# Second chunk of step 10 in its own PSUM banks, and two pairs of products moved, in a two-layer gated-attention and expert kernel

## The diff under test

The second chunk of step 10 (w = 21) has `gate` and `up` in banks 4 and 5. The split of step 11's weights is placed before the chain of the gates: ScalarE's part before `gate_rows`, GpSimd's (now a step of its own, `w_low`) after `gate_scan`, with a wait for `em_in` there. The first `gate` and `up` of step 11 stand alone before the weave with the cells, and the first `gate` and `up` of step 14 are the last products inside it. Chunk 28 uses Tanh instead of Silu. `cell_normalise` gets one more wait of VectorE on its own operations.

```diff
@@ -85,6 +85,11 @@
     return 2 * (u % 2) if u < 24 else 4
 
 
+def hidden_banks(w):
+
+    return (4, 5) if w == 21 else (0, 1)
+
+
 def cell_bank(w):
 
     return (4, 5) if w < 16 else (w % 3, 3 + w % 3)
@@ -94,7 +99,8 @@
 
 
 SILU_STEPS = (3, 4, 5, 6, 7, 8, 14, 15)
-tanh_steps = lambda w: sum(v // 2 not in SILU_STEPS for v in range(w + 1))
+direct_silu = lambda w: w // 2 in SILU_STEPS and w != 28
+tanh_steps = lambda w: sum(not direct_silu(v) for v in range(w + 1))
 
 
 PE_WORK = dict(gate=1, up=1, out=1, score=1, values=1, cell_score=1, cell_values=1, gate_up=1, down=1)
@@ -165,7 +171,7 @@
 
         now = st("gate", 2 * k) + st("up", 2 * k)
         if k + 1 in SPLIT_STEPS:
-            now += st("w_split", k + 1)
+            now += st("w_split", k + 1) + st("w_low", k + 1)
         if k:
             now += st("out", 2 * k - 2)
         if mx is not None and mx < 12:
@@ -223,11 +229,14 @@
 
     first = prepare(0)
     plan += expert(8, 6) + weave(expert(9, 7), first[:3] + [[]] + first[3:5])
-    plan += st("q_high", 1) + st("gate_rows", 0) + st("gate", 20) + st("q_split", 0, 1) + st("out", 18) + st("gate_scan", 0) + st("up", 20)
+    plan += st("q_high", 1) + st("w_split", 11) + st("gate_rows", 0) + st("gate", 20) + st("q_split", 0, 1) + st("out", 18)
+    plan += st("gate_scan", 0) + st("w_low", 11) + st("up", 20)
     plan += st("accumulate", 18) + st("gate_decay", 0) + st("gate", 21) + st("gate_split", 0) + st("up", 21)
-    plan += st("gate_place", 0) + st("out", 19) + st("w_split", 11) + st("accumulate", 19)
-    plan += weave(expert(11, 8) + expert(12, 9) + expert(13, 10), flat([cells(g) for g in range(4)]) + cells_end(3))
-    plan += weave(expert(14, 11) + expert(15, 12), finish(0))
+    plan += st("gate_place", 0) + st("out", 19) + st("accumulate", 19)
+    now, late = expert(11, 8), expert(14, 11)
+    plan += now[:2]
+    plan += weave(now[2:] + expert(12, 9) + expert(13, 10) + late[:2], flat([cells(g) for g in range(4)]) + cells_end(3))
+    plan += weave(late[2:] + expert(15, 12), finish(0))
     plan += st("out", 30, 31) + st("warm", 0) + st("quantise", 0) + st("accumulate", 30, 31)
 
 
@@ -710,9 +719,11 @@
                 if i > 2:
                     mx_round(i)
 
-            def w_split(k):
+            def w_low(k):
 
                 gp.wait_ge(s["w_high_ready"], k - SPLIT_STEPS[0] + 1)
+                if k == 11:
+                    gp.wait_ge(s["em_in"], 1)
                 raw = wexp[:, k % WR, 0:2, :, :].rearrange("p j c d -> p (j c d)").rearrange("p (q o) -> p q o", o=P)
                 low = wexp_r[:, k % WR, 0:2, :, :].rearrange("p j c d -> p (j c d)").rearrange("p (q o) -> p q o", o=P)
                 gp.tensor_tensor(low, raw, w_high[k % 2].bitcast(F32), ALU.subtract).then_inc(s["w_low_ready"], 1)
@@ -742,7 +753,7 @@
                 seq.wait()
                 gp.tensor_tensor(heads, heads, decay.unsqueeze(2).broadcast_to([P, H, HD]), ALU.mult).then_inc(s["keys_ready"], 1)
 
-            steps = dict(w_split=w_split, x_split=x_split, mx_grids=mx_grids, q_split=q_split, state=state, quantise=quantise)
+            steps = dict(w_low=w_low, x_split=x_split, mx_grids=mx_grids, q_split=q_split, state=state, quantise=quantise)
             for name, i in plan:
                 if name in steps:
                     steps[name](i)
@@ -913,17 +924,18 @@
                                       start=(k == 0), stop=(k == KC - 1))
                 m.then_inc(s["logits_done"], 1)
 
-            def half_hidden(w, bk, reader, count, done):
+            def half_hidden(w, j, reader, count, done):
                 k, m = w // 2, w % 2
                 n = k // (NE + 1)
+                bk = hidden_banks(w)[j]
                 claim(bk, reader, count)
                 for kk in range(KC):
-                    weight = wexp[:, k % WR, bk, kk, P * m:P * m + P]
+                    weight = wexp[:, k % WR, j, kk, P * m:P * m + P]
                     if k not in SPLIT_STEPS:
                         terms = [(weight, xnT[:, kk, HALF * n:HALF * n + HALF])]
                     else:
-                        high = w_high[k % 2][:, 4 * bk + 2 * kk + m, :]
-                        low = wexp_r[:, k % WR, bk, kk, P * m:P * m + P]
+                        high = w_high[k % 2][:, 4 * j + 2 * kk + m, :]
+                        low = wexp_r[:, k % WR, j, kk, P * m:P * m + P]
                         terms = [(high, x_high[:, kk, :]), (high, x_low[:, kk, :]), (low, x_high[:, kk, :])]
                     for q, (lhs, rhs) in enumerate(terms):
                         mm = pe.matmul(bank[:, bk, :], lhs, rhs, start=(kk == 0 and q == 0),
@@ -939,7 +951,7 @@
                 if k in SPLIT_STEPS:
                     pe.wait_ge(s["w_low_ready"], k - SPLIT_STEPS[0] + 1)
                     pe.wait_ge(s["x_low_ready"], 1)
-                half_hidden(w, 0, *(("sigmoid_done", w + 1) if k in SILU_STEPS else ("silu_ready", tanh_steps(w))), "a_done")
+                half_hidden(w, 0, *(("sigmoid_done", w + 1) if direct_silu(w) else ("silu_ready", tanh_steps(w))), "a_done")
 
             def up(w):
                 half_hidden(w, 1, "h_ready", w + 1, "b_done")
@@ -1214,8 +1226,8 @@
                 act.wait_ge(s["a_done"], w + 1)
                 if w >= 2:
                     act.wait_ge(s["h_ready"], w - 1)
-                direct = w // 2 in SILU_STEPS
-                act.activation(silu_sb[:, w % 2, :], bank[:, 0, :], ACT.Silu if direct else ACT.Tanh, scale=1.0 if direct else 0.5).then_inc(s["sigmoid_done"], 1)
+                direct = direct_silu(w)
+                act.activation(silu_sb[:, w % 2, :], bank[:, hidden_banks(w)[0], :], ACT.Silu if direct else ACT.Tanh, scale=1.0 if direct else 0.5).then_inc(s["sigmoid_done"], 1)
 
             def mx_turn(i):
                 act.wait_ge(s["mx_turned"], i + 1)
@@ -1525,15 +1537,15 @@
                 k, m = w // 2, w % 2
 
                 v.wait_ge(s["sigmoid_done"], w + 1)
-                direct = k in SILU_STEPS
+                direct = direct_silu(w)
                 if not direct:
-                    v.scalar_tensor_tensor(silu_sb[:, w % 2, :], silu_sb[:, w % 2, :], 1.0, bank[:, 0, :], ALU.add,
+                    v.scalar_tensor_tensor(silu_sb[:, w % 2, :], silu_sb[:, w % 2, :], 1.0, bank[:, hidden_banks(w)[0], :], ALU.add,
                                            ALU.mult).then_inc(s["silu_ready"], 1)
                     v.wait_ge(s["silu_ready"], tanh_steps(w))
                 v.wait_ge(s["b_done"], w + 1)
                 if k >= 2 and m == 0:
                     v.wait_ge(s["o_done"], 2 * (k - 1))
-                v.scalar_tensor_tensor(hid[k % 2][m], silu_sb[:, w % 2, :], 2.0 if direct else 1.0, bank[:, 1, :], ALU.mult,
+                v.scalar_tensor_tensor(hid[k % 2][m], silu_sb[:, w % 2, :], 2.0 if direct else 1.0, bank[:, hidden_banks(w)[1], :], ALU.mult,
                                        ALU.mult).then_inc(s["h_ready"], 1)
 
             def accumulate(o):
@@ -1683,6 +1695,7 @@
                 row = 32 * (b % 2) + HC * c
                 r2 = lambda q: rsum[:, q, :].rearrange("p (t h) -> p t h", t=2)
                 of_group = lambda q: hstat[:, q, n, :].rearrange("p (t h) -> p t h", h=H)[:, 2 * (b % 2):2 * (b % 2) + 2, HC * c:HC * c + HC]
+                seq.wait()
                 seq.add(v.scalar_tensor_tensor(r2(0), t[:, :, :, HD], -1.0, geT[:, n, 0:2, row:row + HC], ALU.mult, ALU.max))
                 dst = tok[:, 2 * b:2 * b + 2, P * c:P * c + P].rearrange("p t (h v) -> p t h v", v=HD)
                 seq.add(v.tensor_tensor(dst, t[:, :, :, 0:HD], lsc[:, P * c:P * c + P].rearrange("p (h v) -> p h v", v=HD).unsqueeze(1)
```

## The computation

```python
def _expert_ffn(x, w1, wg, w2):
    return jax.nn.silu(x @ w1) * (x @ wg) @ w2
...
output = _expert_ffn(x, Ws1, Wsg, Ws2)
for e in range(NUM_ROUTED):
    w_e = jnp.sum(topk_probas * (topk_idxs == e), axis=-1)
    output = output + _expert_ffn(x, W1[e], Wg[e], W2[e]) * w_e[..., None]
...
# layer 1, the cell: batches of 128 steps, 16 heads of width 16
fg_mat = log_f_cum - jnp.transpose(log_f_cum, (0, 1, 3, 2))
log_D = jnp.where(ltr, fg_mat[:, :, 1:, 1:], -jnp.inf) + jnp.transpose(ig, (0, 1, 3, 2))
D = jnp.exp(log_D - max_log_D)
C = jnp.einsum('bhsd,bhtd->bhst', qh, kh) / jnp.sqrt(dh) * D
normalizer = jnp.maximum(jnp.abs(C.sum(-1, keepdims=True)), jnp.exp(-max_log_D))
h = jnp.einsum('bhst,bhtd->bhsd', C / (normalizer + EPS), vh)
```

## Where the time went without the edit

| | |
|---|---|
| median of 3 runs | 444.5 us (442.64 to 454.96) |
| profiled execution's own time | 442.02 us |
| its span | 440.3 us |
| TensorE busy | 394.8 us (90%) |
| VectorE busy | 333.6 us (76%) |
| ScalarE busy | 155.8 us (35%) |
| GpSimd busy | 139.6 us (32%) |
| mean granted TensorE clock | 0.973 |

### One profiled run, no edit

How to read it: one execution, slowest core, us unless ns; L and a number is a source line. 1 busy time by engine, 2 the same in 40 slices (tenths; PEclk the granted TensorE clock), 3 DMA queues, 4 the chain that set the end, 5 groups by cost and what they waited for, 6 DMA issues and landing times. The chain is left out here.

```text
span 440.3 us, 6890 instructions
## 1 busy us (share of the span) xinstructions
PE 394.8 (90%) x2416; PEld 246.0 (56%) x2416; DVE 333.6 (76%) x841; ACT 155.8 (35%) x235; POOL 139.6 (32%) x160
## 2 busy tenths in 40 slices
PE   6899878999999999999979999998979789776875
PEld 2476546645556656666557677764634267542443
DVE  3488638987957679498896758689795965799895
ACT  3456534524412112512443333331126264340331
POOL 4008960058704403534432524034012130011330
PEclk9999999999999999999978999999899899989898
DMA  8820010013132221404978730980001970000001
GB/s 272 250 90 1 2 33 1 2 45 112 38 96 95 72 71 49 141 2 149 222 188 134 124 98 6 185 122 0 1 0 37 131 98 2 2 1 12 25 13 48
DMA packets 33714, 32.69 MB, mean 74 GB/s; under 512 B 3876, under 2 KB 32784, under 8 KB 33680
## 3 DMA queue, kind: packets, MB, share of 16 engines
q1 hardware_dynamic: 31088, 28.99, 29.4%
q0 software_dynamic: 992, 1.68, 1.2%
q10 hardware_dynamic: 1600, 1.57, 1.1%
HBM read 28.04 MB, written 4.19 MB: 73 GB/s over the span
## 5 line engine op out<-in xcount | busy, mean ns | idle before, releaser
L929 PE MATMUL bank<-xnT,wexp 128*128 128x512 f32 x192 | 88.5, 599 | 0.0
L929 PEld LDWEIGHTS bank<-xnT,wexp 128*128 128x128 f32 x192 | 35.9, 192 | 35.7 <-issue 34.7
L955 PE MATMUL bank<-wexp,wT 128*128 128x256 f32 x192 | 51.2, 391 | 2.2 <-DVE x L1547 2.1
L1218 ACT ACTIVATE silu_sb<-bank 128x512 f32<-128x512 f32 x32 | 19.1, 597 | 84.1 <-PE bank L929 84.1
L610 POOL TENSOR_TENSOR mx_grid<-parts,bl 128x1024 bf16<-128x1024 fp8e4 x9 | 17.2, 1910 | 88.1 <-DVE parts L1746 88.1
L595 POOL TENSOR_TENSOR mxraw<-mxraw,mx_grid 128x512 f32<-128x512 f32 x12 | 15.3, 1274 | 91.3 <-DVE mx_grid L1581 91.3
L1414 DVE TENSOR_SCALAR probs<-probs,hi 128x512 f32<-128x512 f32 x64 | 35.3, 603 | 11.8 <-ACT probs L1168 11.7
L1168 ACT ACTIVATE probs<-bank 128x1024 f32<-128x1024 f32 x32 | 32.2, 1025 | 31.2 <-PE bank L841 31.2
L955 PEld LDWEIGHTS bank<-wexp,wT 128*128 128x128 f32 x192 | 35.9, 195 | 12.5 <-issue 8.6
L841 PE MATMUL bank<-qrep,krep 32*128 32x256 f32 x256 | 33.9, 393 | 1.4 <-issue 1.0
L841 PEld LDWEIGHTS bank<-qrep,krep 32*128 32x128 f32 x256 | 22.8, 184 | 12.6 <-issue 10.9
(11 more groups left out here) (276 smaller groups left out, 793.6 us busy)
## 6 DMA issues: line engine op xcount, KB each, us to landing
wexp<-in_L_ffn_W SPq DMA_DIRECT2D x28, 256.0 KB, 4.1
krep<-part_dram SPq DMA_DIRECT2D x32, 128.0 KB, 5.5
qrep<-part_dram SPq DMA_DIRECT2D x32, 128.0 KB, 5.2
wexp<-in_L_ffn_Wg SPq DMA_DIRECT2D x14, 256.0 KB, 4.4
part_dram<-parts POOLq DMA_DIRECT2D x4, 384.0 KB, 3.0
part_dram<-parts SPq DMA_DIRECT2D x4, 384.0 KB, 4.2
x<-in_x ACTq DMA_DIRECT2D x2, 512.0 KB, 7.8
ctx<-in_ctx SPq DMA_DIRECT2D x2, 512.0 KB, 7.3
```

The source lines that it names most:

```text
L929: mm = pe.matmul(bank[:, bk, :], lhs, rhs, start=(kk == 0 and q == 0), stop=(kk == KC - 1 and q == len(terms) - 1))
L955: mm = pe.matmul(bank[:, 2 + pair, D * t:D * t + D], hid[k % 2][m][:, col:col + P], wexp[:, k % WR, 2, m, :], start=(m == 0), stop=(m == 1))
L1218: act.activation(silu_sb[:, w % 2, :], bank[:, 0, :], ACT.Silu if direct else ACT.Tanh, scale=1.0 if direct else 0.5).then_inc(s["sigmoid_ ...
```

## Measured

Change in run time: +0.66%.

| | before | after |
|---|---|---|
| median, 20 runs each | 444.44 us | 447.67 us |
| range | 439.89 to 454.96 | 443.13 to 459.33 |
| ratio to before | | 1.0066, 95% interval 1.0036 to 1.0096 |
| profiled execution's own time | 442.02 us | 443.13 us |
| its span | 440.3 us | 441.3 us |

The kernel became a little slower. The profiled execution after is the shortest of its 20, so its trace tells where time went, and not the whole difference of the medians.

The account below looks back on a forecast made before the run. TensorE's order of work, held by one small chain, was taken to set the time where the change acts. Of 4.3 us gained, 3.5 reach the end: from some 443.5 us to 440.0 us, range 436.5 to 444.0.

Parts of the forecast that it names:

- The removed wait: Step 10's second gate product, bank 0: the 3.29 us wait and 2.50 us after-effect, 5.8 us together, would go.
- Not all of it reaches the cells: First cell exponent, after VectorE's six copies: from 236.60 to near 235.3 us; with products done earlier, 4.3 us ahead.
- GpSimd's split of step 11's weights, moved up, comes before its product is due: GpSimd ahead of step 11: the split, moved up, comes before its product is due; no size given.
- The end stage is VectorE's, so step 14's move gives nothing: After step 14's first products, which only change places: VectorE busy 9.79 of 10 us from 300 to 310, TensorE 7.87.
- The other side: First cell score: query stack lands no earlier, TensorE idles, its clock falls for the dense cell stretch; time 446 us.

Follow-up runs that it names:

- all four experiments: Changed kernel with second state's keys before step 13's split (0.9909); also step 12's split behind the copies (0.9889); step 14's products back (1.033); both moves back (1.0014).

## Looking back

### Why the prediction was wrong

**The outcome and its cause.** Forecast were 440.0 us, in a range of 436.5 to 444.0, and a gain of 3.5 us from a kernel before put at 443.5 us; measured were 447.67 us, a ratio of 1.0066, and 444.44 us before. So the base was 0.9 us too low, and the rest of the miss is the sign of the gain. The main cause is an exchange of two steps in GpSimd's in-order queue, which the prediction did not look at: by moving two products out of the weave, the low part of step 13's weights came ahead of the keys of the second cell state. These keys then waited for ScalarE's high part and for a split of 2.34 us, and TensorE waited 4.08 us for them, with the granted clock at 0.83 of full speed in that stretch. With only these two steps exchanged again the ratio to the kernel before was 0.9909 (0.9867 to 0.9952; by the medians of all executions 443.48 against 445.04 us), and the products between the first cell state and the first turn of the heads took 5.69 us less. The Trainium skill, "TensorE: Matmul & The Clock Gate", section "Architectural detail: the array is 16× 32×32, not 1× 128×128", calls GpSimd's queue strict FIFO on each of its cores. The traces agree: with the steps exchanged again GpSimd began the second keys 0.88 us after the first state's products (253.62 after 252.74), and in the changed kernel 12.8 us after them (261.39 after 248.57), having sat idle for 10.58 us ahead of the split.

**The removed wait.** That 3.29 us for bank 0 and 2.50 us of slower products behind it would go: right. After the change no such wait is in the trace, and the 24 products of step 10 and the first 12 of step 11 run at about one every 0.23 us.

**Not all of it reaches the cells.** The first exponent was put near 235.3 us with 4.3 us gained by then. It came at 236.94 us, and the gain was some 2.5 us (17.41 us from step 10's first product where it was 16.85, with 1.49 and 1.54 us of products done in addition). The step that failed is the length of VectorE's chain ahead of it: six copies were counted with the 2.46 us that they took before, and took 4.04. Their first one began at 232.75 us beside GpSimd's split of step 12's weights (232.74 to 235.08), and was held until that split was over:

```profile
232.75 2.47 DVE L1648 COPY mb<-pvs 32x512 bf16<-32x512 bf16 x1
```

The median copy takes 0.284 us. The trace of before already had a hint: there the first copy began 0.74 us before the end of a split (232.37 to 234.73) and took 0.88 us.

```profile
233.99 0.88 DVE L1636 COPY mb<-pvs 32x512 bf16<-32x512 bf16 x1
```

With the split held until the copies were done, all six took 1.84 us, and the same with both moves of products put back, where that split came later still; in the other two runs, where it began with the copies as in the changed kernel, they took 4.04 and 4.03 us. The moved split of step 11 (226.99 to 229.35) met this chain too: a cast of VectorE that took 0.41 us before took 0.76 us beside it (228.87 to 229.63). The Trainium skill, "SBUF — State Buffer", section "SBUF: two separate sides", describes a port pair as an exclusive lock that GpSimd's operations and VectorE's in a two-port mode take for a whole instruction, while the other engine blocks. These copies agree with it, though the trace does not name their mode: before and after the change the blocked copy ends 0.14 us after the split.

**GpSimd's split of step 11's weights, moved up, comes before its product is due.** Almost: it ended at 229.35 us, and the first product of step 11 followed at 229.45 us after 0.72 us of idle time. But here was the step that mattered: only the split that was moved on purpose was checked, and not what the new order of the list does to GpSimd's other steps. The forecast's sum carried 3.5 of 4.3 us straight from the start of the cells to the end, with no term for what the moves would do in the 50 us between.

**The end stage is VectorE's, so step 14's move gives nothing.** By the number this was close, and nothing in it turned the gain into a loss. From the last turn of the heads to the filler products behind step 15 it was 29.45 us before (291.10 to 320.55) and 23.97 us after (298.72 to 322.69), while the products moved ahead of it take some 3.6 us. The remaining 1.9 us are for the most part the clock: it was 0.93 and 0.90 from 300 to 320 us before and 1.00 after. With both moves of products put back the stretch took 27.77 us at full clock, which leaves only 0.2 us for the move. What the move did shorten is the wait on `x`, from 2.1 to 1.0 us; it was 2.1 us again in both runs that put step 14's products back. With those products alone put back the kernel was slower still, ratio 1.033.

**The other side.** The sentence on it named the query stack. It held the first cell score in all four experiments (1.55, 1.21, 1.6 and 2.4 us), but not in the profiled execution of the change. In two of them the first exponent came 2.2 us sooner after the first product of step 10; in the other two it came at the same 17.4 us, but the eight loads were issued 1.1 and 2.0 us later. Up to there these two run the code of the change, so in other executions of the change this wait may well occur; no trace shows how often. It does not make the loss by itself: with the two steps of GpSimd exchanged again it took 1.55 us, and the kernel was faster than before the change all the same. The forecast had named the right side with another mechanism.

### What to carry to other kernels

Where all engines walk one list, moving a step shifts its neighbours on every engine: before counting a gain, write out each engine's own order before and after, and for each pair that changed places ask what the one now behind is waited for, and what the one now ahead waits for. A step whose input comes late must not be put ahead of one whose input is ready. And a chain on one engine has to be costed with what the others will be doing at that time, not with what it took before: VectorE's six copies took 1.84, 2.46 or 4.04 us here, by where GpSimd's split stood.

### What the runs showed of the hardware

A VectorE copy of 32 x 512 bfloat16 takes 0.28 us alone, and was held for the rest of a GpSimd tensor operation that had begun 0.01 us or 1.62 us earlier: 2.47 and 0.88 us in the traces after and before the change, each ending 0.14 us after GpSimd. A wait of 3.29 us and one of 4.08 us on TensorE were each followed by products at about 0.43 us apart instead of 0.23 (the lower of its two clock levels, 1.2 GHz): for some 5 us from the end of the first wait, and for some 3.5 us after the second, beginning 1.3 us behind its end. The wait's own length was 57% of what it cost in the first case (3.29 of 5.8 us) and 72% in the second (4.08 of 5.69 us). Two equal waits need not cost the same: behind one of 2.13 us in the kernel before, eight products took 3.06 us, and behind one of 2.12 us with both moves put back they took 1.97 us.
